# A graph network, Mamba and mixture-of-experts tower on one core: order of the start, passes of the router, step of the folding and banks of the last sums

**Profiler page.** One profiled execution on the slowest core, in us unless ns is written; L12 is line 12 of the kernel. 1 busy time (PEld: TensorE's weight loads), 2 busy tenths in 40 slices (PEclk: granted clock), 3 DMA queues, 4 the chain that ended last, 5 costly groups with the idle time before them and its releaser, 6 DMA issues.

```text
span 842.4 us, 17522 instructions
## 1 busy us (share of the span) xinstructions
PE 827.7 (98%) x6732; PEld 784.2 (93%) x6732; DVE 654.2 (78%) x1123; ACT 565.8 (67%) x941; POOL 477.6 (57%) x723
## 2 busy tenths in 40 slices
PE   8999999999999999999999999999999999999997
PEld 8999999999999999999999999889999998899897
DVE  6777777877889778788889778688876978876566
ACT  2676776786786866776786676667766677645643
POOL 2556565567857566457655748556566754464233
PEclk9999999999999999999999999999999999999999
DMA  5101100100100101001010010010100100000000
GB/s 190 60 2 23 23 6 17 23 10 16 24 4 21 21 4 25 12 12 25 1 24 18 7 23 13 13 19 5 24 12 14 23 1 14 2 4 4 8 4 10
DMA packets 25285, 16.00 MB, mean 19 GB/s; under 512 B 22387, under 2 KB 24037, under 8 KB 24960
## 3 DMA queue, kind: packets, MB, share of 16 engines
q1 hardware_dynamic: 24974, 14.90, 7.4%
q10 hardware_dynamic: 242, 0.16, 0.1%
HBM read 11.68 MB, written 3.38 MB: 18 GB/s over the span
## 4 chain that ended last, share of the span: by engine, by line
PE 87%; DVE 7%; ACT 3%; issue 1%; DMA 1%; SPq 0%; DVEq 0%
PE ps L506 40%; PE ps L492 9%; PE ps L515 8%; PE ps L516 7%; PE ps L517 7%; PE ps L884 4%; PE ps L869 2%; PE ps L870 1%; PE ps L481 1%; DVE buf_r L1377 1%; PE ps L661 1%; PE ps L700 1%; PE ps L640 1%; PE ps L648 1%; DVE buf L1692 1%
## 5 line engine op out<-in xcount | busy, mean ns | idle before, releaser
L1151 POOL TENSOR_TENSOR buf<-buf,mean_a 128x300 f32<-128x300 f32 x510 | 382.5, 778 | 278.7 <-ACT buf L933 274.0
L506 PE MATMUL ps<-gcn_sb,buf 113*128 113x150 f32 x2736 | 388.9, 294 | 1.2 <-DVE buf_r L1377 1.0
L506 PEld LDWEIGHTS ps<-gcn_sb,buf 113*128 113x128 f32 x2736 | 358.9, 189 | 2.1 <-DVE buf_r L1377 1.6
L923 ACT ACTIVATE buf_r<-ps 128x450 fp32r<-128x450 f32 x342 | 185.5, 547 | 107.3 <-PE ps L506 107.3
L1377 DVE TENSOR_TENSOR buf_r<-ps,buf_r 128x450 fp32r<-128x450 f32 x342 | 209.2, 623 | 56.0 <-ACT buf_r L923 54.8
L933 ACT ACTIVATE buf<-ps,c,bn_t 128x900 f32<-128x900 f32 x171 | 188.3, 1101 | 87.7 <-PE ps L517 86.6
L1402 DVE TENSOR_REDUCE buf<-buf 128x12 f32<-128x900 f32 (+1 forms) x171 | 184.6, 1079 | 1.1 <-POOL buf L1151 0.9
L1382 DVE TENSOR_SCALAR buf<-ps 113x512 f32<-113x512 f32 x171 | 117.8, 689 | 84.4 <-PE ps L492 82.9
L515 PE MATMUL ps<-buf_r,w1g_h 128*128 128x450 f32 x342 | 144.0, 421 | 0.3 <-ACT buf L933 0.2
L517 PE MATMUL ps<-buf_r,w1g_l 128*128 128x450 f32 x342 | 125.7, 367 | 0.0
L516 PE MATMUL ps<-buf_r,w1g_h 128*128 128x450 f32 x342 | 125.6, 367 | 0.0
(11 more groups left out here) (181 smaller groups left out, 636.9 us busy)
## 6 DMA issues: line engine op xcount, KB each, us to landing
buf_g<-gx_rows SPq DMA_DIRECT2D x43, 63.3 KB
gx_rows<-gx_parts SPq DMA_DIRECT2D x21, 126.6 KB, 3.7
moe_sb<-moe SPq DMA_DIRECT2D x1, 2064.0 KB, 13.2
x_tile<-x SPq DMA_DIRECT2D x21, 84.4 KB, 3.6
buf_g<-gx_rows SPq DMA_DIRECT2D x42, 42.2 KB
tail_sb<-tail SPq DMA_DIRECT2D x1, 1397.5 KB, 8.5
buf_g<-gx_rows SPq DMA_DIRECT2D x43, 21.1 KB
gcn_sb<-gcn SPq DMA_DIRECT2D x1, 574.0 KB, 4.1
```

The source lines that it names most:

```text
L506: mm = pe.matmul(g_ps[:, v, at:at + 2 * V], h1[:, par, b, :], g("mix", BR)[:, b % 2 * 2 * V:(b % 2 + 1) * 2 * V], start=(k == 0), stop=(k ...
L923: act.activation(gh[:, par, v * HALF:(v + 1) * HALF], g_ps[:, v, :], ACT.Copy).then_inc(g_high, 1)
L1151: a = pool.tensor_tensor(split(h2w[:, par, :], SF)[:, cols, :], split(h2[:, par, :], SF)[:, cols, :], mean_a[:].rearrange("p (a v) -> p a ...
```

**Starting point.**

- median of 3 runs: 843.99 us (843.82 to 844.12)
- profiled execution, its own time: 844.2 us
- span of its records: 842.4 us
- mean granted clock of PE: 0.998 of full speed
- PE busy: 827.7 us, 98%
- DVE busy: 654.2 us, 78%
- ACT busy: 565.8 us, 67%
- POOL busy: 477.6 us, 57%
- share of the chain that ended last: PE 87%, DVE 7%, ACT 3%, issue 1%, DMA 1%

**Reference program.**

```python
# x: (32, 64, 75, 3): 2048 frames of 75 vertices
def layer(x, A, W, b, g, be, m, v, relu):
    x = jnp.einsum('btvc,co->btvo', x, W)
    x = jnp.einsum('uv,btvo->btuo', A, x) + b
    x = (x - m) * (g * jax.lax.rsqrt(v + 1e-5)) + be
    return jax.nn.relu(x) if relu else x
x = layer(layer(layer(x, ...3 to 128, relu), ...128 to 128, relu), ...128 to 64)
h = x.mean(axis=2)                                  # (32, 64, 64): 2048 tokens of 64
h = h + mamba_and_mlp(layernorm(h))                 # mixer and 256-wide MLP
# the last block is a causal attention (4 heads, 2 key heads), and then
flat = rmsnorm(x, ln2_w).reshape(-1, 64)
probs = softmax(flat @ router_w.T)                  # 8 experts
tp, ti = top_k(probs, 2)
weights = (normalised tp at ti, 0 elsewhere)        # (tokens, 8)
for e in range(8):                                  # every expert on every token, hidden width 170
    hh = silu(flat @ w1[e].T) * (flat @ w3[e].T)
    out = out + weights[:, e:e+1] * (hh @ w2[e].T)
return x + out
```

**Modification.** Seven places are changed. The first layer of step 1 is issued in front of the mix of step 0, and ACT and DVE read its banks in that order. The scaling of the last layer's weights moves from DVE to POOL. The second group's folding of keys, the keys and values, and their first scores come one step later. The router's matmul in float32 becomes one in the replicated form (fp32r, one pass, as the expert matmuls have it), on weights held as a high and a low half side by side, and DVE adds the two halves. The `down` sums of the last four blocks go to banks 6 and 7 instead of 4 and 5. The last tile but one is then gated by ACT expert by expert and summed by POOL; the last tile is gated and summed by DVE, expert by expert, straight from the banks, beginning with the six experts' sums of the earlier blocks.

```diff
@@ -83,6 +83,7 @@
 PARTS = 3
 CHUNKS = TILES // CHUNK
 MOE_BLOCKS = CHUNKS * NHB
+EARLY_EXPERTS = 6
 LAG = 4
 UPS = 4
 LANES = 2
...
@@ -120,7 +121,7 @@
     running_sums=61, gate_y=62, mixer_out=66, add_mixer=67, square_1=68, rsqrt_1=68, add_x=69, normalise_1=70,
     turn_1=71, scale_1=72, fc1_a=73, gelu_a=74, fc1_b=75, gelu_b=76, fc2=77, add_mlp=78, square_2=79,
     rsqrt_2=79, x_rsqrt_2=80, normalise_2=81, x_norm_2=81, turn_2=82, scale_2=83, qk_0=83, rotate_0=84, qk_1=85,
-    rotate_1=86, fold=88, keys_a=89, keys_b=89, make_values=90, copy_values=91, scores_0=91, mask_0=94,
+    rotate_1=86, fold=89, keys_a=90, keys_b=90, make_values=91, copy_values=92, scores_0=92, mask_0=94,
     scores_1=97, shift_0=95, mask_1=98, exp_0=98, probs_0=99, shift_1=99, copy_p0=100, exp_1=100, probs_1=101,
     copy_p1=102, values=105, divide=106, turn_y=107, copy_y=109, project=109, add_attention=110, rsqrt_3=110,
     residual=111, scale_twice=115, turn_tokens=116, tokens_high=117, tokens_low=117, router=118, logits=119,
...
@@ -190,6 +191,11 @@
 def tile_bank(n):
 
     return 4 + n % 2
+
+
+def late_bank(n):
+
+    return 6 + n % 2
 
 
 def offsets(parts):
...
@@ -538,8 +548,8 @@
             keep_running(WARM[3])
             pe.wait_ge(h1_ready[0], 1)
             pe.wait_ge(h1_ready[1], 1)
+            layer0(1)
             mix(0)
-            layer0(1)
             pe.wait_ge(w1g_low, 1)
 
             def tile(i, steps):
...
@@ -749,10 +759,12 @@
 
             def router(g):
                 pe.wait_ge(f_ready[g % LANES], g // LANES + 1)
+                if g == 0:
+                    pe.wait_ge(router_low, 1)
                 for k in range(GT):
                     j = g * GT + k
-                    mm = pe.matmul(ps[:, bank_of(g), k * NE:(k + 1) * NE], f_r[:, j * P:(j + 1) * P].bitcast(F32),
-                                   w("router"), start=True, stop=True)
+                    mm = pe.matmul(ps[:, bank_of(g), k * 2 * NE:(k + 1) * 2 * NE], f_r[:, j * P:(j + 1) * P],
+                                   router_w[:], start=True, stop=True)
                 mm.then_inc(lg_summed[g % LANES], 1)
 
             def bank_read(g, name):
...
@@ -881,11 +893,19 @@
                     if b == 0 and c:
 
                         pe.wait_ge(eo_gated, n - CHUNK + 1)
-                    mm = pe.matmul(ps[:, tile_bank(n), e * C:(e + ne) * C], hh[0:rows, b, t * P:(t + 1) * P],
-                                   m("w2", rows)[:, b * 2 * C:(b * 2 + ne) * C], start=(b == 0),
-                                   stop=(b == NHB - 1), skip_group_check=True)
+                    late = k >= MOE_BLOCKS - LAG
+                    if k == MOE_BLOCKS - LAG and t == 0:
+
+                        pe.wait_ge(lg_ready[(NG - 1) % LANES], (NG - 1) // LANES + 1)
+                    bank = late_bank(n) if late else tile_bank(n)
+                    mm = pe.matmul(ps[:, bank, e * C:(e + ne) * C], hh[0:rows, b, t * P:(t + 1) * P],
+                                   m("w2", rows)[:, b * 2 * C:(b * 2 + ne) * C],
+                                   start=b == 0 or k == MOE_BLOCKS - LAG,
+                                   stop=b == NHB - 1 or k == MOE_BLOCKS - LAG - 1, skip_group_check=True)
                 if b == NHB - 1:
                     mm.then_inc(eo_summed, 1)
+                if k == MOE_BLOCKS - LAG - 1:
+                    mm.then_inc(early_summed, 1)
 
             with pe.Fori(0, LOOP) as i:
                 tile(i, 0)
...
@@ -953,8 +973,8 @@
             act.wait_ge(gcn_rest_loaded, 16)
             act.activation(w1g_h[:], g("w1"), ACT.Copy).then_inc(w1g_high, 1)
             h1_relu(0, 0)
+            h1_relu(1, 1)
             g_copy(0, 0)
-            h1_relu(1, 1)
             act.wait_ge(bn1_ready, 1)
 
             def tile(i, steps):
...
@@ -1071,6 +1091,7 @@
                     act.wait_ge(tail_loaded, 16)
                     act.wait_ge(pad_zero, 1)
                     act.wait_ge(vb_ones, 2)
+                    act.activation(router_w[:, 0:NE], w("router"), ACT.Copy).then_inc(router_high, 1)
                 if at["scale_0"] == s:
                     norm_scale(0, g, w("ln1_w"), w("ln1_b"))
                 if at["copy_xc"] == s:
...
@@ -1132,12 +1153,29 @@
                     silu(j)
                 for grp in range(NG if j >= LAG else 0):
                     pieces(grp, REST + j - LAG)
+            j = TILES - 2
+            act.wait_ge(early_summed, 1)
+            act.wait_ge(out_ready, CHUNKS - 1)
+            for e in range(EARLY_EXPERTS):
+                act.activation(eo[:, 0, e * C:(e + 1) * C], ps[:, tile_bank(j), e * C:(e + 1) * C], ACT.Copy,
+                               scale=gate[:, j, e:e + 1]).then_inc(tile_gated, 1)
+            act.wait_ge(eo_summed, CHUNKS)
+            for e in range(EARLY_EXPERTS - 1, NE):
+                act.activation(eo[:, 1, e * C:(e + 1) * C], ps[:, late_bank(j), e * C:(e + 1) * C], ACT.Copy,
+                               scale=gate[:, j, e:e + 1]).then_inc(tile_gated, 1)
             act.wait_ge(out_ready, CHUNKS)
             act.dma_start(out.rearrange("(j p) c -> p j c", p=P)[:, TILES - 2, :],
                           y_tok[:, TILES - 2, :]).then_inc(stored, 16)
 
         @block.gpsimd
         def _(pool):
+            chain = [0]
+
+            def link(ins):
+                chain[0] += 1
+                ins.then_inc(pool_chain, 1)
+                pool.wait_ge(pool_chain, chain[0])
+
             pool.memset(idle[:], 0.0).then_inc(idle_ready, 1)
             pool.memset(w0_b[:], 0.0).then_inc(pad_rows, 1)
             pool.memset(buf_g[:], TWO_ONES).then_inc(ones_ready, 1)
...
@@ -1254,6 +1285,13 @@
             for a in range(2):
                 pool.memset(spread[a * T:(a + 1) * T, :, a, HD:VW], 1.0).then_inc(vb_ones, 1)
             pool.wait_ge(vb_ones, 2)
+            s2, c2_of, bn2 = bn_t[:, 1, C1 + 1:], c2[:, 0, :], g("bn2")
+            pool.wait_ge(bn1_ready, 1)
+            link(pool.tensor_tensor(s2, s2, bn2[:, 0:C], ALU.mult))
+            link(pool.tensor_tensor(c2_of, bn2[:, 2 * C:3 * C], bn2[:, 3 * C:4 * C], ALU.subtract))
+            link(pool.tensor_tensor(c2_of, c2_of, s2, ALU.mult))
+            link(pool.tensor_tensor(c2_of, c2_of, bn2[:, 4 * C:5 * C], ALU.add))
+            pool.tensor_tensor(w2s[:, 0, :], g("w2"), s2, ALU.mult).then_inc(w2_scaled, 1)
             pool.nop().then_inc(h2_free, 2)
             pool.nop().then_inc(h2_ready, 1)
             with pool.Fori(0, LOOP) as i:
...
@@ -1277,12 +1315,15 @@
                     pieces(grp, REST + k)
                 if k and k % NHB == 0 and k < MOE_BLOCKS:
                     expert_sum(k // NHB - 1)
-            pool.wait_ge(eo_gated, TILES - 1)
-            half = NE * C // 2
-            while half >= C:
-                link(pool.tensor_tensor(eo[:, 0, 0:half], eo[:, 0, 0:half], eo[:, 0, half:2 * half], ALU.add))
-                half //= 2
-            pool.tensor_tensor(y_tok[:, TILES - 2, :], eo[:, 0, 0:C], h_tok[:, TILES - 2, :], ALU.add).then_inc(out_ready, 1)
+            acc, late = eo[:, 0, 0:3 * C], eo[:, 1, (EARLY_EXPERTS - 1) * C:]
+            h, out_row = h_tok[:, TILES - 2, :], y_tok[:, TILES - 2, :]
+            pool.wait_ge(tile_gated, EARLY_EXPERTS)
+            link(pool.tensor_tensor(acc, acc, eo[:, 0, 3 * C:6 * C], ALU.add))
+            link(pool.tensor_tensor(acc[:, 0:C], acc[:, 0:C], h, ALU.add))
+            pool.wait_ge(tile_gated, EARLY_EXPERTS + 3)
+            link(pool.tensor_tensor(acc, acc, late, ALU.add))
+            link(pool.tensor_tensor(acc[:, 0:C], acc[:, 0:C], acc[:, C:2 * C], ALU.add))
+            pool.tensor_tensor(out_row, acc[:, 0:C], acc[:, 2 * C:3 * C], ALU.add).then_inc(out_ready, 1)
 
         @block.vector
         def _(dve):
...
@@ -1359,16 +1400,14 @@
             bn_shift(s1, c1[:], bn1, 1).then_inc(bn1_ready, 1)
             dve.nop().then_inc(h2w_free, 2)
 
-            def last_layer_weights():
-
-                link(bn_shift(s2, c2[:, 0, :], bn2, C))
-                link(dve.tensor_tensor(w2s[:, 0, :], g("w2"), s2, ALU.mult))
+            def last_layer_means():
+
+                dve.wait_ge(w2_scaled, 1)
                 for n, t in enumerate((w2s, c2)):
                     link(dve.tensor_reduce(w2m[:, n:n + 1], t[:, 0, :], AX.X, ALU.add))
                     link(dve.scalar_tensor_tensor(out=t[:, 1, :], in0=w2m[:, n:n + 1].to_broadcast([P, C]),
                                                   scalar=-1.0 / C, in1=t[:, 0, :], op0=ALU.mult, op1=ALU.add))
                 dve.nop().then_inc(w2_ready, 1)
-
 
             def g_low_part(k, par):
                 for v in range(2):
...
@@ -1401,12 +1440,13 @@
                 dve.wait_ge(h2_free, k + 3)
                 dve.tensor_reduce(sums[:, col], split(h2w[:, par, :], SF), AX.X, ALU.add).then_inc(h2w_free, 1)
 
-            for k in range(4):
+            h1_relu(0, 0)
+            h1_relu(1, 1)
+            last_layer_means()
+            g_low_part(0, 0)
```

(47 more changed lines are left out.)

**Effect.** Change in run time: -0.54%.

The changed kernel takes 839.57 us (median of 6 runs, 839.38 to 839.79) against 844.09 us before (843.82 to 844.38), a ratio of 0.9946 with a 95% interval from 0.9934 to 0.9959: 4.5 us faster.

The account below looks back on a forecast made before the run. The prediction took TensorE's queue (98% busy) to bound the kernel, with only the last two microseconds on VectorE and GpSimd. Its terms summed 0.66 + 1.4 + 0.8 + 1.2 = 4.1 us, giving 839.9 us, range 838.7 to 841.8 us.

Parts of the forecast that it names:

- Start: First layer of step 1 before the first mix: ScalarE's bank read is hidden, saving 18.73 - 18.07 = 0.66 us.
- Router: Router groups: four one-pass matmuls, about 0.45 us, replace eight passes, 0.79 us; some 0.35 us in four groups, 1.4 us.
- Folding: Second group's key folding one step later: PE's single 0.9 us wait for the token sums' copy goes; counted 0.8 us.
- The feared collision of the keys: After the folding's shift: keys meet other ScalarE work, so 0.8 us is counted from the 0.9 us wait.
- Tail: After the last matmul: early experts' sums on own banks leave three small steps behind it; saves 1.2 us.
- ScalarE with GpSimd finishes the other tile at about the same time: Kernel end: the other tile is done about when VectorE is, near 839.3 us; part of the 1.2 us saving.
- The prediction's opening: Where the change acts: PE busy 98%, 87% of the wait chain; only two microseconds before the final store are VectorE's and GpSimd's.
- The way to the other side: Folding's shift piles ScalarE work on one step, nine tail steps cost over 0.5 us each: 844.5 us; within 0.2% 0.07.
- the nine steps of VectorE: Kernel end: nine linked steps at 0.25 to 0.30 us each from about 836.75 us, VectorE done near 839.3 us.

Follow-up runs that it names:

- the last two runs: Kernel before with second group's keys, values and first scores one step later, folding unmoved: 843.81 us; changed kernel without two GpSimd adds for one tile: 839.82 us.

**Why the prediction was right, and two of its terms were not.**

The kernel fell from 844.09 to 839.57 us, and the prediction said 839.9 us, within 838.7 to 841.8 us. The main cause is what it named: TensorE's queue paces this kernel (98% busy), and the change takes out stalls and passes of this queue. By the trace the queue is 4.6 us ahead when the last matmul ends (833.50 in place of 838.12 us). With one part alone in the kernel before, the start gave 1.05 us, the one-pass router 1.69 us, the later folding 1.67 us and the new tail 0.09 us, together 4.50 of the 4.52 us. But the forecast sum of 4.1 us hit in part by luck: two terms were wrong by about 1 us each, in opposite directions, and the two others were 0.3 to 0.4 us too low.

1. *Start, forecast 0.66 us, measured 1.05 us alone.* The prediction took the 0.66 us that TensorE stood idle while ScalarE read the first layer's bank. The mechanism held: with the first layer of step 1 ahead of the mix, that read runs while TensorE mixes. The step that failed was to count only the idle time. Between the first first-layer matmul and the first second-layer matmul the trace shows 7.89 us before and 6.91 us after, 0.98 us less. The 0.32 us beyond the idle time lie in the matmuls: the two mixes took 2.29 and 2.31 us before and 2.11 and 2.21 us after, and the two sets of eight first-layer matmuls 0.46 and 0.66 us before and 0.63 and 0.45 us after, nearly the same sum. The duty moved to GpSimd (weights of the last layer) was done at 14.4 us, before VectorE came to need it at 16.4 us; whether the order would have gained as much with this duty left on VectorE was not run.

2. *Router, forecast 1.4 us, measured 1.69 us alone.* The mechanism held. A float32 matmul appears as two records, so a group had eight, 0.79 us; the one-pass group has four and takes 0.35 us. The failed step was to price a one-pass matmul with 16 moving columns like one with 256 (0.12 us); it took 0.088 us. (Four at 0.12 us are also 0.48 us and not the 0.45 us that the prediction went on with, so by its own price the term is 1.2 us.) The Trainium skill, "TensorE: Matmul & The Clock Gate", section "Back-to-back issue gap", says that in a stream of weight loads and matmuls both together set the spacing, and gives about 81 ns for 128 moving columns. The figure is not borne out here: with 128 moving columns the first layer's bf16 matmuls came every 0.056 us (eight in 0.45 us) and the experts' one-pass ones every 0.12 us (20 in 2.41 us). That something beside the moving columns sets the spacing the trace does show: 0.088 us with 16 of them, 0.12 us with 128 and 0.12 us with 256. The Trainium skill, "FP8 and Floating Point Precision", section "TensorE Precision Notes", says that true float32 makes four passes through the array. The trace shows two records for each and a gain of 0.79/0.35 = 2.3 times, not four; how many passes a record stands for no run shows.

3. *Folding, forecast 0.8 us, measured 1.67 us alone.* Here the prediction read one row, TensorE's wait of 0.9 us for the copy of the vertex sums, and even took something off. That wait (0.94 us) was only a little over half of the gain. First, in the kernel before the folding took 1.13 us behind that wait, and after the change it takes 0.86 us without one. Second, in the step behind the folding ScalarE had four key copies (2.42 us) ahead of the ReLU of the second layer, and TensorE waited for it: its next second layer came after 4.20 us, where such a step takes 3.79 us. In the kernel's new order the same copies lie in a step in which TensorE has eight matmuls of the last layer more, and 4.68 us pass there anyway. With the keys a step later and the folding left where it was, the queue moved ahead by 0.46 us; with the folding moved too, by 1.66 us. The feared collision of the keys with other work of ScalarE did not come; moving them took one away.

4. *Tail, forecast 1.2 us, measured 0.09 us alone (0.26 us by its trace).* The failed step was "ScalarE with GpSimd finishes the other tile at about the same time". VectorE did nearly what was forecast: its tile is ready 1.37 us behind the last matmul, where before it took 2.37 us. But the other tile goes through six products on ScalarE (1.33 us), after which only GpSimd may begin, and then five linked adds (0.59, 0.32, 0.59, 0.32, 0.32 us, and 0.07 or 0.08 us between them). It is ready 2.10 us behind the last matmul, so it now sets the end. Its adds were never priced. With two of these adds left out, the end of GpSimd's work came at 1.72 us behind the last matmul and VectorE's stayed at 1.36 us, which shows that GpSimd's chain sets the last arithmetic; the time did not fall with it (839.82 us), as that run's queue had lost 0.6 us elsewhere.

The prediction's opening, that only the last two microseconds belong to VectorE and GpSimd, does not fit the chain that it was read from, which has 7% of the span on VectorE; no term hung on it. The way to the other side that it named, ScalarE's work piled up on one step and small tail steps of over 0.5 us each, did not come: the nine steps of VectorE took 0.27 to 0.31 us each. Nor does it add up: nine steps at 0.5 us in place of 0.28 us cost 2 us, and the way from 839.9 to 844.5 us is 4.6 us, so that the pile would have had to cost 2.6 us, for which it gave no row.

**What to carry to other kernels.**

When an engine is full, a wait on it is worth more than its idle time: look at the matmuls behind the wait and at the next engine's chain, and follow it to where the queue is full again. A stall at one place of a hand-made schedule (a bank shared with work that comes every eighth step) may cost as much as a whole computation made cheaper, so read each single wait of the pacing engine. When a piece on another engine is too long for its step, a step in which the pacing engine has more work of its own hides it. When a tail is split over two chains, price every step of both; the gain is that of the slower one.

**What the runs showed that was not expected.**

- In the chain of waits eight first-layer matmuls took 0.63 to 0.66 us behind a wait and 0.45 us in a full queue, and four folding matmuls 1.13 us and 0.86 us. Most of this is overlap and not speed: by the timeline, which counts each group from its own start, the eight take 0.63 to 0.66 us and 0.61 us, and the four 1.13 us and 1.02 us. In a full queue a group starts about 0.16 us before the last matmul ahead of it ends (the folding at 547.04 us, the matmul ahead of it until 547.20 us); behind a wait it can't.
- Now and then one VectorE operation takes 0.6 us longer. The square of 128x256 at about 660 us took 1.02 us in two profiled executions (the new tail alone, and the changed kernel without two adds) and 0.41 us in those of the kernel before and of the changed kernel. TensorE's wait behind it was 0.82 us in place of 0.21 us, and its queue lost 0.6 us. The times of the kernel before on the chip of the last two runs fell into two clumps, at 843.8 to 844.3 us and at 844.7 to 845.1 us; such an event may be behind that, but no trace of those runs shows it, and its cause is open.
- At the end a GpSimd add of 128x64 took 0.32 us and one of 128x192 0.59 us; ScalarE's 128x64 products with a gate from PSUM came every 0.22 us, VectorE's linked ones every 0.31 us.
